# A fused attention and feed-forward kernel: the row of maxima made one group earlier, two buffers for the extra rows, and a barrier that leaves the stacked loads open

**Profiler page.** How to read it: one execution, slowest core, us unless ns; L and a number is a source line. 1 busy time by engine, 2 the same in 40 slices (tenths; PEclk the granted TensorE clock), 3 DMA queues, 4 the chain that set the end, 5 groups by cost and what they waited for, 6 DMA issues and landing times.

```text
span 4658.7 us, 57579 instructions
## 1 busy us (share of the span) xinstructions
PE 3565.0 (77%) x20618; PEld 1884.0 (40%) x20618; DVE 2906.1 (62%) x7506; ACT 1547.8 (33%) x3130; POOL 1382.0 (30%) x1580
## 2 busy tenths in 40 slices
PE   3668877788777887788776887778877788778876
PEld 2333434344434444344343443434444344434323
DVE  5635584865838566585656757486583865749437
ACT  1213333333323333233332333333333333323341
POOL 1321132332414223241323413233141422324214
PEclk8779988899888998899988998889998899989887
DMA  1012101121020210202102111112101121020200
GB/s 57 1 34 74 29 19 35 32 62 34 3 58 10 62 35 3 67 1 62 35 3 67 40 31 28 35 32 62 35 3 35 32 62 34 3 66 1 71 19 10
DMA packets 96911, 160.62 MB, mean 34 GB/s; under 512 B 13905, under 2 KB 33233, under 8 KB 95569
## 3 DMA queue, kind: packets, MB, share of 16 engines
q1 hardware_dynamic: 96592, 156.60, 13.0%
HBM read 81.05 MB, written 58.72 MB: 30 GB/s over the span
## 4 chain that ended last, share of the span: by engine, by line
PE 33%; DVE 27%; issue 17%; POOL 12%; ACT 5%; DMA 4%; SPq 1%; POOLq 0%; DVEq 0%; another core or an unknown queue 0%; ACTq 0%
DVE NM L1327 5%; POOL HQ L683 5%; PE PS L1032 5%; POOL SC L678 3%; PE PS L926 3%; DMA BIG<-content_parts_d 3%; PE PS L807 2%; PE PS L741 2%; PE PS L776 2%; DVE SC L1273 2%; DVE ST L1239 2%; PE PS L777 2%; PE PS L1037 2%; PE PS L759 2%; PE PS L1011 2%
## 5 line engine op out<-in xcount | busy, mean ns | idle before, releaser
L1086 ACT ACTIVATE BIG<-PS 128x512 f32<-128x512 f32 (+3 forms) x1536 | 701.2, 489 | 928.2 <-PE PS L777 925.3
L1327 DVE TENSOR_REDUCE NM<-PS 128x1 f32<-128x512 f32 (+3 forms) x1536 | 803.8, 549 | 126.1 <-PE PS L762 108.0
L759 PE MATMUL PS<-BIG 128*128 128x512 f16 (+3 forms) x1536 | 498.0, 355 | 302.9 <-DVE NM L1327 210.9
L776 PE MATMUL PS<-BIG 128*128 128x512 f16 (+3 forms) x1536 | 514.7, 342 | 132.0 <-ACT BIG L1086 50.3
L926 PE MATMUL PS<-WGU_hi,SC 128*128 128x352 f16 x2048 | 500.2, 339 | 79.8 <-DVE SC L1447 67.4
L678 POOL TENSOR_TENSOR SC<-SC 128x352 f16<-128x352 f32 x256 | 238.9, 933 | 926.2 <-DVE SC L1282 926.2
L777 PE MATMUL PS<-QX,KX 128*128 128x512 f16 (+3 forms) x1536 | 508.6, 338 | 0.0
L630 POOL TENSOR_SCALAR_AFFINE_SELECT BIG<-BIG 128x512 f32<-128x512 f32 x256 | 165.0, 645 | 894.0 <-ACT BIG L1086 892.9
L654 POOL TENSOR_TENSOR SC<-SC 128x512 f32<-128x512 f32 x128 | 162.1, 1266 | 815.1 <-DVE SC L1485 815.1
L683 POOL TENSOR_TENSOR HQ<-SC,BMH 128x352 f16<-128x352 f16 x512 | 391.4, 786 | 20.1
L759 PEld LDWEIGHTS PS<-BIG 128*128 128x128 f16 x1536 | 152.7, 101 | 583.7 <-DVE NM L1327 411.0
(11 more groups left out here) (188 smaller groups left out, 6214.6 us busy)
## 6 DMA issues: line engine op xcount, KB each, us to landing
BIG<-rope_parts_d SPq DMA_DIRECT2D x192, 256.0 KB, 3.8
rope_parts_d<-SC SPq DMA_DIRECT2D x128, 256.0 KB, 2.4
BIG<-content_parts_d SPq DMA_DIRECT2D x128, 128.0 KB, 5.4
XU<-n_L_attn_a_hidden_states SPq DMA_DIRECT2D x8, 1024.0 KB, 5.6
content_parts_d<-SC SPq DMA_DIRECT2D x64, 128.0 KB, 2.5
XV<-XU SPq DMA_DIRECT2D x8, 1024.0 KB, 4.8
out_y<-XV SPq DMA_DIRECT2D x8, 1024.0 KB, 4.5
content_parts_d<-CLQ SPq DMA_DIRECT2D x32, 128.0 KB, 2.6
```

The lines of the kernel that those rows point to most:

```text
L759: last = mm(o[:, 0:w], q[:, s, qt * P:(qt + 1) * P], kk[:, s, k0:k1], start=True, stop=not diagonal)
L776: mm(o[:, 0:q1 - q0], kk[:, s, kt * P:(kt + 1) * P], q[:, s, q0:q1], start=True, stop=False)
L1086: ac.activation(PT[:, n % 2, s, 0:q1 - q0], ring(u, kind)[:, 0:q1 - q0], ACT.Exp, scale=SCALE_B).then_inc(e_done, 1)
L1327: ve.tensor_reduce(out, o[:, 0:k1 - k0], AX.X, ALU.max, negate=True).then_inc(m_done, 1)
```

**Timings so far.**

| | before |
|---|---|
| time, median of 3 | 4666.96 us |
| the profiled execution's span | 4658.7 us |
| TensorE matmul busy | 3565.0 us (77%) |
| VectorE busy | 2906.1 us (62%) |
| ScalarE busy | 1547.8 us (33%) |
| GpSimd busy | 1382.0 us (30%) |
| chain that ended last, by engine | PE 33%, DVE 27%, issue 17%, POOL 12% |

**Task.**

```python
def attention_b(x):                      # x: 8 x 1024 x 256
    kv_c = rms_norm(x @ W_kv) * g_kv     # rank 64
    q_c = x @ W_q                        # rank 128
    k = concat(heads(kv_c @ W_kdec, 16), rope(heads(x @ W_krope, 32)))
    q = concat(heads(q_c @ W_qdec, 16), rope(heads(q_c @ W_qrope, 32)))
    v = heads(kv_c @ W_vdec, 16)
    scores = causal(q @ k.T / sqrt(48))
    return merge(softmax(scores) @ v) @ W_o

x = x + attention_a(layernorm(x))
x = x + ffn(layernorm(x))
x = x + attention_b(layernorm(x))
x = x + ffn(layernorm(x))
```

**Change tried.** QX and KX get two buffers, taken in turn by group. The five loads of the extra rows are issued at the end of the stacking, in the phase before, into the other buffer. The maxima of the next group are combined, transposed and written into its QX in a step R at the end of groups 0, 1 and 2, and step N stays in group 0 alone. The phase ahead of group 0 no longer waits for the stacked loads nor for the extra ones: they count on two semaphores of their own, which TensorE and ScalarE wait for in group 0's phase. The planned times of group 0's steps begin 4.0 units later. The scratch for DMA descriptors is set to 4096.

```diff
-T_LENGTH = {"M": 0.8, "N": 2.5, "E": 0.9, "X": 0.5, "O": 1.5}
-M_LAG, X_LAG, N_LAG, E_LAG, CAUSAL_LAG = 1.72, 1.0, 1.5, 0.6, 0.7
+T_LENGTH = {"M": 0.8, "N": 2.5, "E": 0.9, "X": 0.5, "R": 0.6, "O": 1.5}
+M_LAG, X_LAG, N_LAG, R_LAG, E_LAG, CAUSAL_LAG = 1.72, 1.0, 1.5, 0.4, 0.6, 0.7
+M_START = 4.0
...
-    steps = [("M", i) for i in range(n_x if g == 0 else 0)] + [("N", 0)]
+    steps = [("M", i) for i in range(n_x)] + [("N", 0)] if g == 0 else []
...
-    steps += [("O", 0), ("O", 1)]
-    times = [sum(T_LENGTH[kind] for kind, _ in steps[:u]) for u in range(len(steps) + 1)]
+    steps += ([("R", 0)] if g < 3 else []) + [("O", 0), ("O", 1)]
+    start = M_START if g == 0 else 0.0
+    times = [start + sum(T_LENGTH[kind] for kind, _ in steps[:u]) for u in range(len(steps) + 1)]
...
-        QX = sb("QX", [P, T], F16)
-        KX = sb("KX", [P, G, T], F16)
+        QX = sb("QX", [P, 2, T], F16)
+        KX = sb("KX", [P, 2, G, T], F16)
...
-            def extras():
+            def extras(g, landed):
-                sp.dma_start(QX[32:96, :], CLQ[:, :]).then_inc(extras_in, 16)
+                sp.dma_start(QX[32:96, g % 2, :], CLQ[:, :]).then_inc(landed, 16)
                 for s in range(G):
-                    sp.dma_start(KX[32 + 16 * s:48 + 16 * s, s, :],
-                                 CHK[16 * s:16 * s + 16, :]).then_inc(extras_in, 16)
+                    sp.dma_start(KX[32 + 16 * s:48 + 16 * s, g % 2, s, :],
+                                 CHK[16 * s:16 * s + 16, :]).then_inc(landed, 16)
             def stack(g):
+                landed = stacked if g else stacked_first
...
-                sp.wait_ge(stacked, 16 * STACK_DMAS)
+                extras(g, extras_in if g else extras_first)
+                if g:
+                    sp.wait_ge(stacked, 16 * STACK_DMAS)
+                    sp.wait_ge(extras_in, 16 * 5)
             def group_phase(p, n, old, new, b):
-                extras()
+                if n == 0:
+                    sp.wait_ge(stacked_first, 16 * STACK_DMAS)
+                    sp.wait_ge(extras_first, 16 * 5)
...
-                sp.wait_ge(extras_in, 16 * 5)
-                close(p)
+                close(p, n == 0)
...
                     if kind in ("M", "X"):
-                        if kind == "X" and i == 0:
-                            pe.wait_ge(stacked, 16 * STACK_DMAS)
+                        if i == 0:
+                            pe.wait_ge(stacked if kind == "X" else stacked_first, 16 * STACK_DMAS)
...
+                    elif kind == "R":
+                        rows = 2 if g == 0 else 1
+                        pe.wait_ge(nm_ready, rows)
+                        tr(o[0:32, 0:P], NM[:, :, :].rearrange("p s t -> p (s t)"), IDF[:, :]).then_inc(nm_psum, 1)
                     elif kind == "E":
...
-                        if i == 0:
+                        if i == 0 and g == 0:
                             pe.wait_ge(mrow_ready, 1)
-                            pe.wait_ge(extras_in, 16 * 5)
+                            pe.wait_ge(extras_first, 16 * 5)
...
-                    elif kind == "N":
-                        if g == 0:
-                            dve.wait_ge(m_done, G * NCH)
+                    elif kind in ("N", "R"):
+                        rows = 2 if kind == "R" and g == 0 else 1
+                        dve.wait_ge(m_done, G * NCH * rows)
                         ve.tensor_tensor(NM[:, :, 4:8], NM[:, :, 4:8], NM2[:, :, :], ALU.min).then_inc(nm_ready, 1)
-                        yield t + N_LAG + 0.6
-                        dve.wait_ge(nm_psum, 1)
-                        ve.tensor_tensor(QX[0:32, :].rearrange("p (j n) -> p j n", j=NT),
+                        yield t + (N_LAG + 0.6 if kind == "N" else R_LAG + 0.3)
+                        dve.wait_ge(nm_psum, rows)
+                        ve.tensor_tensor(QX[0:32, (g + (kind == "R")) % 2, :].rearrange("p (j n) -> p j n", j=NT),
```

More of the change, by code:

```diff
@@ L289, in build @@
         released = [sem("released_0"), sem("released_1")]
+        stacked_first = sem("stacked_first")
+        extras_first = sem("extras_first")
         phase_sems = []
@@ L421, in build, with project_group @@
         XU_PARTS, XV_PARTS = [(tuple(range(n)), tuple(range(n, NT))) for n in (XU_FIRST, XV_FIRST)]
-        def project_group(g, beside=True):
-            return ("project", (g, beside), 14.5)
+        def project_group(g):
+            return ("project", (g,), 14.5)
         def feed_forward(*args):
@@ L472, in whole_program @@
             run_phase(eng, 2, None, [feed_forward(XU, range(NT), True)], library)
-            run_phase(eng, 3, None, [LATENTS, project_group(0, False)], library)
+            run_phase(eng, 3, None, [LATENTS, project_group(0)], library)
             for n in range(4):
@@ L485, in _, with close @@
         def _(sp):
-            def close(p):
+            def close(p, first_group=False):
                 sp.wait_ge(arrived, 4)
                 sp.sem_clear(range(FIRST_SEM, LAST_SEM + 1))
+                if first_group:
+                    sp.sem_clear(stacked_first)
+                    sp.sem_clear(extras_first)
                 sp.sem_clear(arrived)
@@ L528, in stack @@
                         sp.dma_start(dst[32 * j:32 * j + 32, :, :], rope_parts_d[side, part, :, :]
-                                     .rearrange("(s p) t -> p s t", p=32)).then_inc(stacked, 16)
+                                     .rearrange("(s p) t -> p s t", p=32)).then_inc(landed, 16)
                     for j, part in enumerate((0, 0) if side == 0 else (0, 1)):
                         sp.dma_start(dst[96 + 16 * j:112 + 16 * j, :, :], content_parts_d[side, part, :, :]
-                                     .rearrange("(s p) t -> p s t", p=16)).then_inc(stacked, 16)
-                sp.wait_ge(stacked, 16 * STACK_DMAS)
+                                     .rearrange("(s p) t -> p s t", p=16)).then_inc(landed, 16)
+                extras(g, extras_in if g else extras_first)
+                if g:
+                    sp.wait_ge(stacked, 16 * STACK_DMAS)
+                    sp.wait_ge(extras_in, 16 * 5)
             def group_phase(p, n, old, new, b):
-                extras()
+                if n == 0:
+                    sp.wait_ge(stacked_first, 16 * STACK_DMAS)
+                    sp.wait_ge(extras_first, 16 * 5)
                 if n == 1:
@@ L605, in prologue @@
                 for m in (IDF[:, :], IDB[:, :], IDH[:, :], TRI[:, :],
-                          VB[:, :, :, :, :].rearrange("p a t s d -> p (a t s d)"), KX[:, :, :], QX[:, :],
+                          VB[:, :, :, :, :].rearrange("p a t s d -> p (a t s d)"), KX[:, :, :, :], QX[:, :, :],
                           WD[0][:, :, :], WD[1][:, :, :], HQ[:, :, :, :]):
@@ L646, in att_a, with project @@
                                          pattern=[[1, P]], channel_multiplier=-1).then_inc(acausal_done, 1)
-            def project(g, beside, t0, k, before):
+            def project(g, t0, k, before):
                 for n in range(4):
@@ L772, in attend @@
                         q0, q1, _ = e_range(kt, c)
-                        if i == 0:
+                        if i == 0 and g == 0:
                             pe.wait_ge(mrow_ready, 1)
-                            pe.wait_ge(extras_in, 16 * 5)
+                            pe.wait_ge(extras_first, 16 * 5)
                         mm(o[:, 0:q1 - q0], kk[:, s, kt * P:(kt + 1) * P], q[:, s, q0:q1], start=True, stop=False)
-                        mm(o[:, 0:q1 - q0], KX[:, s, kt * P:(kt + 1) * P], QX[:, q0:q1],
+                        mm(o[:, 0:q1 - q0], KX[:, g % 2, s, kt * P:(kt + 1) * P], QX[:, g % 2, q0:q1],
                            start=False, stop=True).then_inc(e_psum, 1)
@@ L1006, in latents, with project @@
                 pe.wait_ge(qc_ready, 2)
-            def project(g, beside, t0, kf, before):
+            def project(g, t0, kf, before):
                 yield t0
@@ L1206, in project @@
                         act.wait_ge(pj_psum, u + 1)
-                        if beside:
-                            act.wait_ge(extras_in, 16 * 5)
+                        if g == 1:
+                            act.wait_ge(extras_first, 16 * 5)
                         ac.activation(CHI[side][0:64, cols], B7[0:64, :], ACT.Copy).then_inc(hi_ready, 1)
@@ L1293, in prologue @@
                     chain[0].go(ve.tensor_copy(o[:, :, 1, :], w[:, :, 0, :]))
-                for s in range(G):
-                    chain[0].go(ve.tensor_copy(KX[0:32, s, :], SEL[:, s:s + 1].broadcast_to([32, T])))
+                for a in range(2):
+                    for s in range(G):
+                        chain[0].go(ve.tensor_copy(KX[0:32, a, s, :], SEL[:, s:s + 1].broadcast_to([32, T])))
                 chain[0].go(ve.memset(NMA[:, :, :], 0.0))
@@ L1320, in attend @@
                         continue
-                    yield t + {"M": M_LAG, "N": N_LAG - 0.2, "X": X_LAG, "O": 0.5}[kind]
```

(3 more changed lines are left out.)

**Effect.** The edit hardly moved the run time (+0.28%).

The changed kernel is slower: 4681.56 us (median of 11 runs) against 4668.25 us for the kernel before, measured again beside it (11 runs); the ratio is 1.0028, with a 95% interval of 1.0019 to 1.0038. The forecast was 4627 us.

A forecast was written before the change was run, and what follows sets the result against it. The prediction took TensorE, in order and close to full where the change acts, to stop only at phase starts. Its terms gave 4.5 to 5 us per batch row, about 40 us over 8 rows: 4627 us, range 4592 to 4661.

The forecast's parts named there:

- holding the maxima back gives up to half of it back: Group 0's start, paced by VectorE: the later maxima return up to half the barrier's some 2 us, charged 1 us per row.
- About 5 us per row from the waits at the starts of groups 1 to 3, less 1.5 us for the new step: Starts of groups 1 to 3: TensorE idle of 0.7, 2.5 and about 2 us saved; step R costs 0.5 us in three groups.
- Some 2 us per row from the barrier: Start of group 0: barrier opens some 2 us earlier, limited by about 3 us of issuing five extra loads; 3.88 us issue stays.
- The strongest way to slower: In-order queues: delayed maxima and the R wait cost some 3 us per row net, giving 4690 us; chance of slower 0.12.
- 5 - 1.5 + 2 - 1: Per batch row: waits at group starts, less step R, plus barrier, less late maxima; given as 4.5 to 5 us gain.

**Why the prediction was wrong: the hold was priced by the late maxima, and its cost comes with the stretched plan.**

**The main cause.** The time went up from 4668 to 4682 us because of the hold. The change plans group 0's own steps 4.0 units later, and the program spreads that phase's side tasks over its planned length, so the hold moves the feed-forward chain later as well (below, the stretch). That hold, put alone into the kernel before, took the time from 4672 to 4712 us (ratio 1.0092, 1.0066 to 1.0118); taken out of the changed kernel, it gave 4655 us instead of 4682. The rest of the change, taken together, is a gain: without the hold it has a ratio of 0.9970 (0.9955 to 0.9986).

**How it costs.** Group 0 ends some 18 to 21 us after the last link of the feed-forward chain on VectorE, and ahead of that link VectorE is the fullest engine. In the phase traced of the changed kernel that link comes 5.1 us later (177.91 instead of 172.85 us), and VectorE idles 6.9 us more ahead of it. The maxima products start 10.7 us into the phase instead of 4, but only 2.4 of the 6.9 us lie in the first 20 us; 4.1 us lie 80 to 140 us into the phase, where the feed-forward runs. Starting the maxima late is harmless by itself: in the kernel before with only the group's own steps late, group 0 took 188.0 us instead of 188.9, and the time was 4663 us (ratio 0.9988, 0.9974 to 1.0001). It has the same gap at the start, and makes it up: the later gap is missing, and 12 of the reductions that make the maxima, late as they were, fell behind the last link, into time that VectorE has to spare. The stretch takes that escape away, since the link is planned later by as much: 7 fall there in the changed kernel, as before the change. In the changed kernel with only the stretch undone 12 fell there again, and the time was 4652 us (ratio 0.9959, 0.9947 to 0.9972), as good as with the whole hold taken out. The two halves of the hold don't add up: late steps alone cost nothing and the stretch alone 11 to 15 us (4685 us, ratio 1.0023), together 40 to 43 us. That the stretch is needed is shown by these runs; how the two together come to so much more is read from one phase of each kernel, and stays argued.

**The step that failed: "holding the maxima back gives up to half of it back".** The prediction charged the hold with 1 us per batch row. It measured 40 to 43 us over eight rows, 5.0 to 5.4 us per row, in the kernel before, and 27 us, 3.4 us per row, in the changed kernel. The prediction looked at the first 46 us of the phase and at the late start alone; that the planned length also divides the side tasks stood in the plan's formula and wasn't followed to the phase's end: a cost put at nothing without a reason.

**"About 5 us per row from the waits at the starts of groups 1 to 3, less 1.5 us for the new step": about half of it.** The waits did go: TensorE was busy 6.22 of the first 6.60 us of group 1 and 6.49 of those of group 2, where it had been 6.00 of 6.70 and 4.09 of 6.60 us. But moving the row to the preceding group was worth 1.9 us per row, not 3.5 (4697 us with the row at the group's start, 4682 us with it moved, all else of the change kept). It was priced as if idle time taken from a start left the phase. In the group 1 that was traced it came back 30 us on, in a stretch of ten microseconds where TensorE waits for the layer norm of the next row: 6.16 us busy there before, 4.23 us after. The phase's length stayed, 120.6 and 121.0 us. The new step's own cost was set too low for group 0, as far as one execution of each can tell: 1.5 us longer with it than without, against 0.5 us charged. Moving the row does one thing more that the prediction has no term for: step N is planned at 2.5 units and the new step at 0.6, so the planned length of group 0 grows by 0.6 units and those of groups 1 to 3 shrink by 1.9, 1.9 and 2.5, and the side tasks are spread with them. No run sets that apart from the waits.

**"Some 2 us per row from the barrier": right, with the hold in place.** The barrier ahead of group 0 opened 3.0 us after VectorE's last work instead of 4.8 us. The open barrier with the early loads and the two buffers was worth 16 us over eight rows (4712 us with the hold alone, 4697 us with these added). The mechanism was read rightly too: SyncE's issue of the five extra loads, 3.0 us, took the place of the wait for the landing.

**The strongest way to slower** was put at 4690 us, by late maxima and the new step's wait in the in-order queues. The time came near that, 4682 us, by another route: the late maxima cost nothing alone, and the step is a net gain. That the figure is near is luck.

**The sum again, by runs.** The prediction's own terms, 5 - 1.5 + 2 - 1, make 4.5 us per row and 36 us in all, where it forecast about 40. With the hold at its measured 5.0 to 5.4 us instead of 1 the same sum is about nothing, 0.1 to 0.5 us per row; with 1.9 instead of 3.5 us for the moved row it is a loss. Going from the kernel before to the changed one run by run, the hold adds 43 us, the barrier with the buffers takes 16 and the moved row 15, against 13 measured. These three are steps of one path, so that they add up proves nothing; each size holds only with the parts ahead of it in place. Their signs are clear, for the times of the kernels don't overlap (4709.27 to 4718.38 us with the hold alone, 4693.97 to 4699.83 us with the barrier and the buffers, 4674.49 to 4690.16 us with the row moved too). The two small terms are differences of 0.003 between ratios whose own intervals are 0.002 to 0.005 wide, so their sizes are rough. The smaller scratch for descriptors and the second buffers weren't tried by themselves; they are in the barrier's term. Not settled: the changed kernel without the hold should by these terms be 31 us faster than the kernel before, and it was 14 to 17 us faster. Its group 0 still takes 193.0 us in its trace and not 188.9, of which up to some 2 us may lie in the execution that was traced; no run opens the barrier or moves the row without the hold.

**What to carry to other kernels.**

Where one number both delays a program's steps and sets the length over which its side tasks are spread, price both, and at the far end of the phase: find the last chain, see which engine is full ahead of it, and ask what moves in front of that chain or behind it. Idle time at a phase's start is a gain only if the phase's end moves; look for the next place where the same engine waits for something else, for the idle time may come back there.

**What the runs showed of the hardware.**

TensorE starts about 4 us late where a phase is reached by the jump back to the head of the kernel's loop. After the first batch row, group 0's phase is reached in three ways: the second row enters the loop straight from the code ahead of it, the next five come by the jump, the last by leaving the loop. The first TensorE instruction came 0.19 us, then 3.88 to 4.14 us, then 0.34 us after the release in the kernel before, and a phase inside the loop's body began 0.10 us after it. The chain of waits of the kernel before at the last of these; at a barrier that is reached by the jump, the line of issue reads 3.88 us instead of 0.34:

```profile
4130.23 5.44 DMA BIG<-content_parts_d
...
4135.87 0.01 SPq L491
4135.88 0.34 issue
4136.22 0.28 PE PS L759
```

The Trainium skill, in "Advanced Engine Details and Errata", section "Control Flow Timing", gives about 108 ns for a compare-and-branch; the delay behind this jump was over 35 times that, and the measurement decides. What the 4 us consist of, no run here shows. A candidate is the loading of instructions: in the 4.2 us from 1910.2 us on, behind such a jump, the trace of the kernel before lists six DMA packets of the kind "instruction" (0.06 MB); in the 4.1 us behind leaving the loop (from 4135.9 us) there were three, and in the first 4 us of groups 1 and 2 (from 1542.4 and 1663.2 us) none and one.

The granted clock of TensorE may take part in how group 0 lost time. In the first tiles of the feed-forward, a pair of the same products took 0.79 us in the kernel after and 0.46 us in the kernel before (timeline of TensorE; after, then before):

```profile
1444.92 0.61 PE L966 MATMUL PS<-IDH,SC 128*128 128x128 f16 x8 [2.46 <-DVE XV L1435]
...
1445.68 0.79 PE L941 MATMUL PS<-WGU_lo,SC 128*128 128x352 f16 x2
```

```profile
1440.15 0.61 PE L951 MATMUL PS<-IDH,SC 128*128 128x128 f16 x8 [2.83 <-DVE XV L1419]
1440.59 0.46 PE L926 MATMUL PS<-WGU_hi,SC 128*128 128x352 f16 x2
1440.89 0.46 PE L926 MATMUL PS<-WGU_lo,SC 128*128 128x352 f16 x2
```

TensorE had waited 2.5 us ahead of them in the one and 2.8 us in the other, and was granted 0.67 over 1444.70 to 1449.90 us there, against 1.00 over 1440.70 to 1443.60 us before; the wait of VectorE for these products grew from 2.32 to 3.89 us. At VectorE's next long wait it was the other way round: TensorE was granted 0.68 in the kernel after (1476.70 to 1481.50 us) and 0.54 in the kernel before (1469.00 to 1472.70 us), and VectorE still waited longer, 4.35 us instead of 3.18. These are differences seen in one phase of each; no run sets the clock apart from the order of the work.
